# Routed rows split into two 16-bit halves before they are sent, and turned by a transposing DMA when they are fetched

## The edit

Before a graph is sent, ScalarE now writes its normalised rows, multiplied by 16 (SX), into the f32 buffer `xn`, and GpSimd writes from there a high half (a cast to f16) and a low half (the difference, as f16) into `pay`, in the place of the 256 f32 values. A row keeps its 1060 bytes. In the second stage SyncE fetches a tile in two DMAs: one with transpose=True, which brings the 256x512 16-bit values turned straight into `gxh`, and a plain one for the gates and token numbers, 9 words of each of the 256 rows. The transposes on TensorE, and the high and low halves on ScalarE and VectorE behind them, are gone, and the fetch waits for the end of the hidden layer of the tile two before it in place of its transposes.

```diff
--- before.py
+++ after.py
@@ -175,7 +175,7 @@
 
         stats, mv = sb("stats", [P, U, T, 6]), sb("mv", [P, U, T, 2])
         rstd, ve, mhalf = sb("rstd", [P, U, T]), sb("ve", [P, U, T]), sb("mhalf", [P, T])
-        nmean, shift = sb("nmean", [P, U, T]), sb("shift", [P, U, T])
+        nmean, shift, scaled = sb("nmean", [P, U, T]), sb("shift", [P, U, T]), sb("scaled", [P, U, T])
         sd0c = sb("sd0c", [P, U, T, 2])
         dpart, drest = sb("dpart", [P, U, T, 4], BF16), sb("drest", [P, U, T])
         drow = [sb(f"drow{u}", [3, N], BF16)[:, :] if u != LATE else slot_sb("drow", u, [N], BF16)[0:3, :] for u in range(U)]
@@ -203,7 +203,7 @@
         tex, tst, tge = (words[:, (E1 + k) * TABLE:(E1 + k + 1) * TABLE] for k in range(3))
         tile_expert, tile_row = sb("tile_expert", [1, TABLE], I32), sb("tile_row", [1, TABLE], I32)
 
-        gx = [pay[u][:, 0:2, :] for u in MS]
+        gx = [pay[u][:, 0:2, 0:ROW - D] for u in MS]
         gxh = [xt[u][:, 0, :].bitcast(F16).rearrange("p (s k n) -> p s k n", s=2, k=KC) for u in MS]
         ah = [xn[u][:, 0:2, :].rearrange("p a b -> p (a b)").bitcast(F16).rearrange("p (c n) -> p c n", c=HC) for u in MS]
         al = [xn[u][:, 2:4, :].rearrange("p a b -> p (a b)").bitcast(F16).rearrange("p (c n) -> p c n", c=HC) for u in MS]
@@ -223,6 +223,7 @@
 
 
         rows = nc.dram_tensor("rows", [E1 * REGION + SLOTS, ROW], F32, kind="Internal").ap()
+        rows16 = rows.bitcast(F16)
         low_d = nc.dram_tensor("low_d", [3 * E1, P, 2 * HID], F16, kind="Internal").ap()
         parts_d = nc.dram_tensor("parts_d", [3, NB], BF16, kind="Internal").ap()
         x_v = a["x"].rearrange("(b t p) d -> b p t d", p=P, t=T)
@@ -290,10 +291,7 @@
         s_col = sem("tile_columns_copied")
         s_yb = sem("expert_out_biased")
         s_padw = sem("padding_written")
-        s_gx = sems("rows_loaded", 2)
-        s_gtr = sem("rows_transposed")
-        s_gxh = sem("rows_hi_ready")
-        s_gxl = sem("rows_lo_ready")
+        s_gt, s_gc = sems("rows_loaded_turned", 2), sems("row_columns_loaded", 2)
         s_bsel = sem("tile_biases_selected")
         s_sel = sem("tile_columns_selected")
         s_h = sem("hidden_ready")
@@ -460,18 +458,25 @@
             eng.wait_ge(s_table, 1)
             eng.wait_ge(s_padw, 16 * E1)
             eng.wait_ge(s_add, ADD0)
+
+            def load_tile(r, v):
+
+                eng.dma_start(gxh[v].rearrange("p s k n -> p (s k) n"), rows16[bass.ds(r, SLOTS), 0:2 * D], transpose=True).then_inc(s_gt[v], 16)
+                eng.dma_start(gx[v], rows[bass.ds(r, SLOTS), D:ROW].rearrange("(s p) d -> p s d", p=P)).then_inc(s_gc[v], 16)
+
             for j in range(2):
                 r = eng.value_load(tile_row[0:1, j + 1:j + 2], min_val=0, max_val=E1 * REGION)
-                eng.dma_start(gx[j], rows[bass.ds(r, SLOTS), :].rearrange("(s p) d -> p s d", p=P)).then_inc(s_gx[j], 16)
+                load_tile(r, j)
             with eng.Fori(0, TILES // 2) as i:
                 for v in range(2):
 
                     hold(eng, s_col, at(i, 4, 2 * v + 2))
-                    hold(eng, s_gtr, at(i, 2, v + 1))
+                    hold(eng, s_h, at(i, 2 * HC, (v + 1) * HC))
                     r = eng.value_load(tile_row[0:1, bass.ds(i * 2 + v + 3, 1)], min_val=0, max_val=E1 * REGION)
-                    eng.dma_start(gx[v], rows[bass.ds(r, SLOTS), :].rearrange("(s p) d -> p s d", p=P)).then_inc(s_gx[v], 16)
+                    load_tile(r, v)
             for v in range(2):
-                eng.wait_ge(s_gx[v], 16 * (TILES // 2 + 1))
+                eng.wait_ge(s_gt[v], 16 * (TILES // 2 + 1))
+                eng.wait_ge(s_gc[v], 16 * (TILES // 2 + 1))
             eng.wait_ge(s_add, ADD0 + TILES * 2 * 16)
 
         @block.gpsimd
@@ -524,7 +529,12 @@
                     if j in (0, 3):
                         st.did(eng.tensor_scalar(nmean[:, u, :], mv[:, u, :, 0], -1.0, 0.0, ALU.mult, ALU.add))
                     rsqrt(rstd[:, u, v], mv[:, u, v, 1], v, 1.0, LN_EPS, s_rstd[u])
-                    if j in (0, 3):
+                    if j == 3:
+                        eng.wait_ge(s_rstd[u], at(i, 5, n + 1))
+                        st.did(eng.tensor_scalar(scaled[:, u, :], rstd[:, u, :], SX, 0.0, ALU.mult, ALU.add))
+                        st.wait()
+                        eng.tensor_tensor(shift[:, u, :], nmean[:, u, :], scaled[:, u, :], ALU.mult).then_inc(s_shift[u], 1)
+                    elif j == 0:
                         eng.wait_ge(s_rstd[u], at(i, 5, n + 1))
                         eng.tensor_tensor(shift[:, u, :], nmean[:, u, :], rstd[:, u, :], ALU.mult).then_inc(s_shift[u], 1)
                 elif name.startswith("x2"):
@@ -536,8 +546,16 @@
                     split(2 * (i * U + u) + int(name[-1]))
                 elif name == "send":
 
+                    eng.wait_ge(s_xn3[u], at(i, T, T))
+                    if i:
+                        eng.wait_ge(s_scat[u], i * 2 * T * 16)
+                    halves = pay[u].bitcast(F16)
+                    hi, lo = halves[:, :, 0:D], halves[:, :, D:2 * D]
+                    st.did(eng.tensor_copy(hi, xn[u]))
+                    st.wait()
+                    st.did(eng.tensor_tensor(lo, xn[u], hi, ALU.subtract))
+                    st.wait()
                     eng.wait_ge(s_slot[u], at(i, 1, 1))
-                    eng.wait_ge(s_xn3[u], at(i, T, T))
                     for k in range(2):
                         for t in range(T):
                             eng.indirect_dma_start(rows, bass.IndirectOffsetOnAxis(slot[:, u, k, t:t + 1], 0),
@@ -609,12 +627,9 @@
                 elif name in ("xn0", "xn3"):
                     j = int(name[-1])
                     eng.wait_ge(s_shift[u], at(i, 2, j // 3 + 1))
-                    if j and i:
-
-                        eng.wait_ge(s_scat[u], i * 2 * T * 16)
-                    x, o, ready = (xr[u], pay[u], s_xn3) if j else (xin[u], comb[u], s_xn0)
+                    x, o, ready, scale = (xr[u], xn[u], s_xn3, scaled) if j else (xin[u], comb[u], s_xn0, rstd)
                     for t in range(T):
-                        eng.activation(o[:, t, 0:D], x[:, t, :], ACT.Identity, scale=rstd[:, u, t:t + 1],
+                        eng.activation(o[:, t, 0:D], x[:, t, :], ACT.Identity, scale=scale[:, u, t:t + 1],
                                        bias=shift[:, u, t:t + 1]).then_inc(ready[u], 1)
                 elif name.startswith("row"):
                     b = filled(("row", int(name[3])))
@@ -676,10 +691,6 @@
 
 
             write_padding(eng, range(1, E1, 2))
-            eng.wait_ge(s_gtr, 1)
-
-            def rows_hi(v):
-                eng.activation(gxh[v][:, 0, :, :], ptr[v][:, :].rearrange("p (k n) -> p k n", k=KC), ACT.Copy, scale=SX).then_inc(s_gxh, 1)
 
             def gated_hi(v, c):
                 eng.activation(ah[v][:, c, :], av[c], ACT.Copy, scale=SX / SZ).then_inc(s_ah, 1)
@@ -694,8 +705,6 @@
                     if c >= 1:
                         eng.wait_ge(s_av, at(i, 2 * HC, n * HC + c))
                         gated_hi(v, c - 1)
-                eng.wait_ge(s_gtr, at(i, 2, n + 2))
-                rows_hi(1 - v)
                 eng.wait_ge(s_av, at(i, 2 * HC, n * HC + HC))
                 gated_hi(v, HC - 1)
 
@@ -707,7 +716,6 @@
                     ins = eng.activation(ys[q][:, s, :], ys[q][:, s, :], ACT.Copy, scale=gsel[:, q, s:s + 1])
                 ins.then_inc(s_ys, 1)
 
-            rows_hi(0)
             tile(0, 0, 0)
             with eng.Fori(0, TILES // 2) as i:
                 for q in range(2):
@@ -893,17 +901,10 @@
             run_graphs("tensor", step)
 
 
-            def turn_tile(v):
-                for c in range(KC):
-                    for s in range(2):
-                        ins = eng.transpose(ptr[v][:, c * SLOTS + s * P:c * SLOTS + (s + 1) * P],
-                                            gx[v][:, s, c * P:(c + 1) * P], ident[:, :])
-                ins.then_inc(s_gtr, 1)
-
             def hidden(i, n, v):
 
                 e = eng.value_load(tile_expert[0:1, bass.ds(i * 2 + n + 1, 1)], min_val=0, max_val=E1 - 1)
-                eng.wait_ge(s_gxl, at(i, 2, n + 1))
+                eng.wait_ge(s_gt[v], at(i, 16, 16 + 16 * (n // 2)))
                 for c in range(HC):
                     if n:
 
@@ -936,19 +937,13 @@
                             m += 1
                 ins.then_inc(s_yp, 1)
 
-            eng.wait_ge(s_gx[0], 16)
-            turn_tile(0)
             eng.wait_ge(s_wsp, 1 + 3 * E1)
             eng.wait_ge(s_low, 32 * E1)
             eng.wait_ge(s_table, 1)
             hidden(0, 0, 0)
-            eng.wait_ge(s_gx[1], 16)
-            turn_tile(1)
             with eng.Fori(0, TILES // 2) as i:
                 for q in range(2):
                     hidden(i, q + 1, 1 - q)
-                    eng.wait_ge(s_gx[q], at(i, 16, 32))
-                    turn_tile(q)
                     expert_out(i, q, q)
```

(14 more changed lines are left out.)

## The program it belongs to

```python
x = x + L0_gnn(layernorm(x), adj, ...)      # graph attention, elu
x = x + L0_ffn(layernorm(x), ...)           # 4 experts, top 2, then rms norm
x = x + L1_gnn(layernorm(x), adj, ...)      # graph attention, top 16 kept
x = x + L1_ffn(layernorm(x), ...)           # 8 experts, top 2

def _layernorm(x, axis=-1, eps=1e-05):
    m = jnp.mean(x, axis=axis, keepdims=True)
    v = jnp.var(x, axis=axis, keepdims=True)
    return (x - m) / jnp.sqrt(v + eps)

def _L1_ffn_ref(x, router_w, router_b, fc1_w, fc1_b, fc2_w, fc2_b):
    logits = (jnp.einsum('btd,ed->bte', x, router_w) + router_b) / temp
    topk_val, topk_idx = jax.lax.top_k(logits, TOP_K)
    weights = jax.nn.softmax(topk_val, axis=-1)
    onehot = jax.nn.one_hot(topk_idx, n_experts, dtype=x.dtype)
    cw = jnp.einsum('btk,btke->bte', weights, onehot)
    h = jnp.einsum('btd,efd->btef', x, fc1_w) + fc1_b
    h1, h2 = jnp.split(h, 2, axis=-1)
    a = jax.nn.silu(h1) * h2
    y = jnp.einsum('bteh,edh->bted', a, fc2_w) + fc2_b
    out = jnp.einsum('bted,bte->btd', y, cw)
    return out
```

## Baseline

| | |
|---|---|
| time, median of 3 | 1740.18 us (1738.85 to 1740.54) |
| profiled execution | 1740.9 us, span 1738.6 us |
| TensorE matmuls busy | 1568.2 us, 90% of the span |
| VectorE busy | 1302.8 us, 75% |
| ScalarE busy | 1007.8 us, 58% |
| GpSimd busy | 602.3 us, 35% |
| chain that ended last | PE 80%, DVE 15%, ACT 2%, DMA 1%, issue 1%, POOL 1% |
| first matmul of the second stage | 1131.66 us |

### Profiler output for the unedited kernel

The page is one execution under the profiler, slowest core; times in us unless marked ns, Lnnn a source line. Parts: engine busy times, 40 slices in busy tenths (PEclk is TensorE's granted clock), DMA queues, the critical chain, the costliest instruction groups (busy, mean ns, idle before and its releaser), DMA issues.

```text
span 1738.6 us, 36444 instructions
## 1 busy us (share of the span) xinstructions
PE 1568.2 (90%) x10576; PEld 1187.8 (68%) x10577; DVE 1302.8 (75%) x4155; ACT 1007.8 (58%) x2144; POOL 602.3 (35%) x645
## 2 busy tenths in 40 slices
PE   5789889989989989989999986399999999999996
PEld 3466566565565565665666654289999999999996
DVE  4689899899899899889888786356666666666664
ACT  3466666667667667667666654155555555555553
POOL 1232353353353353343133122323333333333333
PEclk9889889889889889889989987699999999999998
DMA  5211221221221231222011051424344344443443
GB/s 160 73 55 50 79 92 53 76 94 55 74 93 55 74 95 54 73 80 73 14 62 38 1 207 38 112 47 64 61 68 65 61 64 63 67 66 61 64 68 46
DMA packets 91249, 121.62 MB, mean 70 GB/s; under 512 B 9619, under 2 KB 70163, under 8 KB 91030
## 3 DMA queue, kind: packets, MB, share of 16 engines
q1 hardware_dynamic: 53126, 72.49, 13.8%
q0 software_dynamic: 26848, 36.54, 12.7%
q10 hardware_dynamic: 11184, 11.48, 2.0%
HBM read 67.10 MB, written 53.37 MB: 69 GB/s over the span
## 4 chain that ended last, share of the span: by engine, by line
PE 80%; DVE 15%; ACT 2%; DMA 1%; issue 1%; POOL 1%; SPq 0%; POOLq 0%; DVEq 0%; ACTq 0%
PE bank L916 22%; PE bank L831 12%; PE bank L933 11%; PE bank L855 10%; PE bank L870 4%; PE bank L821 4%; PE bank L813 3%; PE bank L758 3%; DVE top L1140 2%; PE bank L852 2%; DVE top L1156 2%; PE bank L899 2%; DVE xn L1144 2%; PE bank L878 2%; DVE stage L1165 1%
## 5 line engine op out<-in xcount | busy, mean ns | idle before, releaser
L916 PE MATMUL bank<-xt,f1h 128*128 128x256 f16 x2272 | 377.8, 273 | 3.3 <-DVE xt L1316 3.3
L560 POOL DMA_INDIRECT out<-whx,tsel x142 | 221.4, 1559 | 392.3 <-ACT whx L707 314.1
L916 PE MATMUL bank<-xt,late 128*128 128x256 f16 x1136 | 310.5, 273 | 0.0
L1332 DVE SCALAR_TENSOR_TENSOR S<-bank,bsel,S 128x256 f32<-128x256 f32 x284 | 137.3, 483 | 152.6 <-ACT S L693 152.6
L916 PEld LDWEIGHTS bank<-xt,f1h 128*128 x2272 | 222.8, 98 | 30.3 <-issue 4.0
L693 ACT ACTIVATE S<-bank,bsel 128x256 f32<-128x256 f32 x284 | 134.1, 472 | 109.6 <-PE bank L916 109.4
L933 PE MATMUL bank<-f2h,xn 128*128 x1136 | 197.5, 273 | 0.0
L831 PE MATMUL bank<-whx,S 128*128 128x256 f32 x704 | 183.8, 408 | 1.2 <-ACT S L644 0.6
L707 ACT ACTIVATE whx<-whx,gsel 128x256 f32<-128x256 f32 x142 | 64.5, 501 | 167.1 <-DVE whx L1351 167.1
L933 PE MATMUL bank<-late,xn 128*128 x568 | 154.8, 273 | 0.0
L831 PEld LDWEIGHTS bank<-whx,S 128*128 128x128 f32 x704 | 139.0, 207 | 23.1 <-issue 4.1
(11 more groups left out here) (274 smaller groups left out, 3595.5 us busy)
## 6 DMA issues: line engine op xcount, KB each, us to landing
pay<-rows SPq DMA_DIRECT2D x72, 265.0 KB, 2.8
adj<-in_adj SPq DMA_DIRECT2D x16, 1024.0 KB, 7.6
late<-in_f SPq DMA_DIRECT2D x24, 512.0 KB, 4.1
low_d<-late SPq DMA_DIRECT2D x24, 256.0 KB, 4.4
xin<-in_x SPq DMA_DIRECT2D x11, 512.0 KB, 5.3
out<-xr ACTq DMA_DIRECT2D x11, 512.0 KB, 2.9
late<-low_d SPq DMA_DIRECT2D x8, 512.0 KB, 7.4
late<-in_x SPq DMA_DIRECT2D x5, 512.0 KB, 5.3
```

The costliest lines, as they stand in the source:

```text
L560: eng.indirect_dma_start(out, bass.IndirectOffsetOnAxis(tsel[:, q, s:s + 1], 0), ys[q][:, s, :], None, compute_op=ALU.add).then_inc(s_add, 16)
L916: ins = eng.matmul(pmm[c][:, half * SLOTS:(half + 1) * SLOTS], w[:, bass.ds(e, 1), k, f:f + P].rearrange("p e f -> p (e f)"), gxh[v][:, s, ...
L1332: eng.scalar_tensor_tensor(av[c], pmm[c][:, SLOTS:2 * SLOTS], bsel[:, v, HC + c:HC + c + 1], th[c], ALU.add, ALU.mult).then_inc(s_av, 1)
```

## Expected

The prediction took TensorE alone to set the second stage's pace. From 1740.2 us it took off 30.5 for the transposes and added 10 for the conversion, giving 1719.7; it said 1719 us, range 1704 to 1762.

## Timing with the edit

Change in run time: +0.27%.

The changed kernel takes 1743.0 us in the median (1739.41 to 1753.07, 20 runs); the kernel before, 1739.98 us (1737.21 to 1741.76, 20 runs). The ratio is 1.0027, 95% interval 1.0015 to 1.0039: slower by about 3 us. The profiled execution of the changed kernel is its longest, 1753.07 us (span 1751.2 us), 10 us over the median, so the loss read from it in the first stage is about that much too large.

A forecast was written before the change was run, and what follows sets the result against it.

The forecast's parts named there:

- The four transposes of a tile are worth 30.5 us: Second stage, TensorE: removing four transposes saves 0.43 us a tile, 30.5 us over 71 tiles.
- its start, which was forecast to stay: Start of the second stage: the first tile was expected to start about when it did before.
- The transposing fetch fits into 10.5 us: Second stage, transfers: the new fetch, in place of one landing in 2.8 us, may take 10.5 us and was expected to fit.
- The rival, transfers that set the pace: Second stage: transposing fetches hold the transfer engines, 11.2 us a tile, 1958 us in all; chance of slower overall 0.28.
- The conversion in the first stage costs 10 us: First stage, GpSimd: a cast and subtraction per graph, 3.2 us, cost 0.6 us a graph by proportion, 10 us in all.

## Looking back

### Why the prediction was wrong

It gave 1719 us (1704 to 1762) and a chance of 0.68 for faster; measured were 1743.0 us and slower by 0.27%. The time lies in the range only because the range was wide; its direction was missed. The second stage gained 35 us; the first lost 38, of which the conversion on GpSimd made 25, and 13 came with the rest of the change.

*The four transposes of a tile are worth 30.5 us.* Right. TensorE sets the pace of the second stage; a tile went from 8.28 to 7.85 us, and from the last send to the end the stage is 35.3 us shorter. The other 5 us lie mostly at its start, which was forecast to stay: the first matmul came 25.2 us after the start of the last send and comes 22.7 us after it, and a wait of 1.8 us for the halves of the second tile is gone.

*The transposing fetch fits into 10.5 us.* Right: 3.9 us to landing, beside 2.5 us for the gates and token numbers. The rival, transfers that set the pace, did not happen, although the busy share of the DMA engines rose from 0.41 to 0.51 and GpSimd's scatters waited 52 us in all for earlier ones, before 15. TensorE waited for a fetch only at the first tile.

*The conversion in the first stage costs 10 us.* This is the step that failed. It was priced by proportion, 0.6 us a graph for 3.2 us of GpSimd, from what the splitting of weights costs, which is work of the same kind in another place. Measured, with the conversion alone taken out of the changed kernel the time fell from 1743.0 to 1718.0 us: 25 us, 1.6 us a graph. Two operations of the same size and type, put in its stead into a stretch where GpSimd stood idle, cost 5.7 us, less than the 10 us by proportion. So the price depends on the place. Where the conversion stands, VectorE has two steps with two f32 inputs in SBUF, and they wait for GpSimd's instructions to end: the second rose from 692 to 1609 ns in the mean of its larger group, and where the two were read one by one they took 3.76 us in place of 1.36, 2.4 us more. Right behind them VectorE makes the parts for which TensorE waits, 25.7 us in 900 us of the run.

*The main cause.* Of the 38 us that the first stage lost, 25 us go with GpSimd's conversion, most likely because it holds up VectorE right ahead of the parts for which TensorE waits. Making VectorE late in the same place by 2.6 us a graph with other work, with nothing added to GpSimd, raised the time from 1718.0 to 1743.6 us, as much as the conversion does, with the same waits of TensorE for the same parts (29.7 us in 900, 25.7 in the changed kernel). That such a delay is enough is thus shown; the whole conversion with VectorE left free was not measured, since cutting it into quarters only put the hold-up on the small steps that make the parts, and took 1754.1 us. The strongest rival, that GpSimd itself is late, is a real but smaller price: kept busy as long by operations that move almost no data, it raised the time by 11.8 us, and left VectorE at 674 and 692 ns. The two do not add up, since 11.8 and 25.6 are more than 25: where VectorE is late, most of GpSimd's lateness seems to be hidden behind it. In the changed kernel ScalarE waits only 12 us for GpSimd's shift, and 57 us where GpSimd alone was late.

The Trainium skill, page "SBUF — State Buffer", section "SBUF: two separate sides", says that VectorE (with two SBUF inputs against a GpSimd operation that reads SBUF) and GpSimd share a pair of ports as an exclusive lock, held for a whole instruction. The trace agrees: the step that began during the cast and the one that began during the subtraction ended 0.55 us after that cast and that subtraction did; alone they take 0.67 and 0.69 us.

*What the conversion leaves unexplained.* Without it the first stage is still 13 us longer than before. Taking out the extra scaling step on GpSimd too brought 1711.4 us, so this 0.2 us step ahead of a shift is likely worth 5 to 7 us; the rest stays open. The prediction had neither. The clock is a candidate for all of it: it was 0.930 before and 0.920 without the conversion. With two levels of which the lower is half the upper, TensorE spent 2 x (1 - clock) x span at the lower one, 243 us before and 275 us without the conversion; 32 us more at half speed are worth up to 16 us, an estimate. Without the scaling step the three shorter executions have 0.923 to 0.925, and the one that was as long as with it has 0.920. What lowers the clock is not shown.

*Waits and clock.* A wait of TensorE is not the whole price, and not always paid in full. In 400 to 700 us the granted clock fell from 0.92 to 0.87, and eight matmuls that took 1.99 us at the upper level took 3.63 where the granted clock was 0.54. Among the 20 executions of the changed kernel the twelve of 1739 to 1744 us have a mean clock of 0.919 to 0.923, as has the kernel without the conversion (0.920 to 0.921), and are about 23 us longer than it; the four of 1749 to 1753 us have 0.908 to 0.913. So most of the 25 us comes without a lower clock, and the clock makes the spread. How the 23 us divide was not read, since only the longest execution was profiled.

Where the clock rose, it hid waits. Up to the last send, and against the kernel without the conversion, TensorE stood idle 19.7 us more with the two operations moved away and 14.3 us more with VectorE late. But with them moved it was busy 13.3 us less for the same matmuls (clock 0.930), and with VectorE late 10.2 us more (0.918). VectorE was held up as long by the moved operations, 27 us in all, as by the conversion, 26 us. So the 5.7 us are what is left of larger waits after a faster clock, and of the 19 us between them and the 25 us up to 13 may be the clock's. Why it rose in one place and not in the other is open.

### What to carry to other kernels

Price work that moves to another engine in the place where it lands: look which steps of the neighbouring engine run at that moment, whether they share its path to memory, and who waits behind them. A cost by proportion from the same work elsewhere was low by a factor of 2.5. Where one operation holds up a partner, cutting it into pieces may only move the wait: here to the pieces themselves and to the small steps behind, 11 us slower in all. And read TensorE's idle time and its clock beside the time: two variants that make it wait alike can differ by 20 us.

### What the runs showed of the hardware

VectorE's 128x512 operations with two f32 inputs in SBUF did not run at their pace beside GpSimd's 128x1024 cast and subtraction: they went from 0.67 and 0.69 us to 1.32 and 2.44, and both ended 0.55 us after GpSimd's. With GpSimd's work in four pieces VectorE took 0.73 us, and each piece 0.66 us in the mean, where a quarter of the whole cast is 0.30; in one graph two pieces beside VectorE's elu took 0.86 and 0.85 us and the next, behind it, 0.40.

Small operations of VectorE were held up too. A 128x2 sum of two inputs, 0.16 us alone, took 0.60 us in the mean beside GpSimd's moved cast and subtraction, and a 128x4 cast with one input, 0.19 us in the changed kernel, took 0.65 beside the quarters.

A DMA that turns 256 rows of 512 16-bit values, read at a pitch of 1060 bytes, landed in 3.9 us beside scatter-adds, where the plain fetch of the same rows took 2.8; fetching 36 bytes of each of 256 rows took 2.5 us.

In one graph, 2.3 us after a wait of 2.3 us, eight 128x256 f32 matmuls of TensorE took 3.63 us and not 1.99, at a granted clock of 0.54 and not 1.00. The clock granted in the stretch of 400 to 700 us was 0.87 of full, so part of the time the engine ran below its 2.4 GHz, at the lower level of 1.2 GHz, in a stretch where it waited about 2 us for these parts once a graph; before the change, with waits of at most 0.3 us there, the granted clock was 0.92.
